# A two-layer language-model tower on one core: feature products of the linear attention in two side-by-side halves, its other matmuls spread over more places, and the exponent's clip split between two engines

### Which function is being tuned?

```python
def _compute_features(z, omega, quad_nodes, quad_weights):
    nrm = jnp.linalg.norm(z, axis=-1, keepdims=True)
    zn = z / jnp.maximum(nrm, 1e-12)
    proj = jnp.einsum('bhtd,rhdm->rbhtm', zn, omega)
    poly = proj ** 2 * inv_sqrt_m
    exp_arg = jnp.clip(proj * sqrt_2s - s, -20.0, 20.0)
    prf = jnp.exp(exp_arg) * inv_sqrt_m
    fused = poly * prf * sqw
    ...
# _forward, causal over each sequence of 256:
qkv = x @ w_qkv.T + b_qkv
qf = _compute_features(q, ...); kf = _compute_features(k, ...)
ctx = einsum('bhtf,bhtfd->bhtd', qf, cumsum(kf * v))
den = max(einsum('bhtf,bhtf->bht', qf, cumsum(kf)), 1e-6)
out = (ctx / den) @ w_out.T + b_out
```

### Which lines change?

A unit's feature product becomes two matmuls, each with half of the contraction rows (64) and half of the columns (256), into two banks; the weights of query and key are laid out in blocks of four heads so that each half finds its rows, on the host. One of the two shared fill banks is given up for that, so in the steady state every fill goes through one bank, in smaller pieces spread over more units, each taken out a unit later. The router makes its logits with tokens on the partitions, in a free corner of a score bank, and no longer turns them; the ranks lie in such a corner too. ScalarE now makes a Relu of (20 - argument) from both banks, the Square, and then the Exp of (20 - that) from SBUF; VectorE's clip and product become one instruction that also has the lower bound. In the opening VectorE weighs and adds the rows that ScalarE weighed and GpSimd added. Layer norm scales of two pairs are computed together where both are due.

```diff
-    F_BANK, A_BANKS, AV_BANK = c.bank[0], 2, c.bank[6]
+    F_BANKS, F_PARTS, A_BANKS, AV_BANK = (c.bank[0], c.bank[1]), c.ps[:, 0:2, 0:T], 2, c.bank[6]
-    E = (c.bank[1], c.bank[7])
+    BOTH, ONE = (c.bank[7], c.bank[1]), (c.bank[7], c.bank[7])
...
+    def prepare_banks(j):
+
+        return BOTH if first(j) else ONE
...
+    def corner(u, n):
+
+        return c.bank[A_BANKS + 2 * (u % 2)][:, 3 * P:3 * P + n]
...
-                pe.wait_ge(s["zT_ready"], (j + u // UNITS) * 4 + p * 2 + g // HALF + 1)
-            pe.wait_ge(s["ex_ready"], freed(j, u))
+                all_turned = DC * 2 if first(j) and u == 0 else p * 2 + g // HALF + 1
+                pe.wait_ge(s["zT_ready"], (j + u // UNITS) * 4 + all_turned)
+            pe.wait_ge(s["bounded"], freed(j, u))
             pe.wait_ge(s["pr2_ready"], freed(j, u))
-            pe.matmul(F_BANK, c.omega[:, g, :], zT[parity(q, u)][:, p, g // HALF, :],
-                      start=True, stop=True).then_inc(s["f_made"], 1)
-
-        def scores(j, u):
+            at = g // 2 % 2 * T
+            for part in two:
+                r = slice(BLOCK * HD * part, BLOCK * HD * (part + 1))
+                ins = pe.matmul(F_BANKS[part][:, 0:T], c.omega[r, g, :],
+                                zT[parity(q, u)][r, p, g // HALF, at:at + T], start=True, stop=True)
+            ins.then_inc(s["f_made"], 1)
...
+        def scores(j, u, corner_work=None):
+            if corner_work is not None:
+                corner_work()
...
-        def turn_x(j):
-            pe.wait_ge(s["x_ready"], j + 1)
-            if not first(j):
-                pe.wait_ge(s["zT_ready"], j * 4)
-            for p in two:
-                turn_tiles(pe, c, E[p], xn[:, p * TT:(p + 1) * TT], DC).then_inc(s["x_turned"], 1)
-
-        def make_qk(j, p):
-
-            for t in two:
-                if p == 0:
-                    pe.wait_ge(s["xT_ready"], turn(j, t))
-                else:
-                    pe.wait_ge(s["qk_ready"], j * 4 + t + 1)
+        def turn_x(j, p):
+
+            pe.wait_ge(s["x_ready" if p else "x_part"], j + 1)
+            if p and not first(j):
+                pe.wait_ge(s["xT_ready"], turn(j, 0))
+            turn_tiles(pe, c, prepare_banks(j)[p], xn[:, p * TT:(p + 1) * TT], DC).then_inc(s["x_turned"], 1)
+
+        def make_qk(j, p, t):
+
+            bank = prepare_banks(j)[t]
+            if p == 0 and t == 0:
+                pe.wait_ge(s["xT_ready"], turn(j, 0 if first(j) else 1))
+            elif not first(j):
+                pe.wait_ge(s["qk_ready"], j * 4 + 2 * p + t)
+            elif p == 0:
+                pe.wait_ge(s["xT_ready"], turn(j, 1))
+            else:
+                pe.wait_ge(s["qk_ready"], t + 1)
+            for k in range(DC):
+                ins = pe.matmul(bank, xT[p][:, k, t * P:(t + 1) * P], c.wqkvT[:, k, 0:2 * D],
+                                start=k == 0, stop=k == DC - 1)
+            ins.then_inc(s["qk_made"], 1)
...
-        def router(j):
+        def router(j, out):
 
             pe.wait_ge(s["x2T_ready"], turn(j, 1))
-            for p in two:
+            for n in range(PT):
+                t = n % TT
                 for k in range(DC):
-                    ins = pe.matmul(E[0][0:EXP, p * T:(p + 1) * T], c.gateT[:, k, :], x2T[p][:, k, :],
-                                    start=k == 0, stop=k == DC - 1)
-            ins.then_inc(s["lT_made"], 1)
-
-        def turn_logits(j):
-            wait_apart(pe, c.passed, s["lT_ready"], j + 1)
-            for n in range(PT):
-                ins = pe.transpose(E[1][:, n * EXP:(n + 1) * EXP], lT_of(j)[:, n * P:(n + 1) * P],
-                                   c.ident[0:EXP, 0:EXP])
+                    ins = pe.matmul(out[:, n * EXP:(n + 1) * EXP], x2T[n // TT][:, k, t * P:(t + 1) * P],
+                                    c.gateT[:, k, :], start=k == 0, stop=k == DC - 1)
             ins.then_inc(s["l_made"], 1)
 
...
+                in_corner = None
+                if place and u == 2:
+                    def in_corner():
+                        ranks(j - 2, corner(u + 2, (PT + 1) * EXP))
+                if finish and prepare and u == 15:
+                    def in_corner():
+                        router(j - 1, corner(u + 2, PT * EXP))
                 if u + 2 < UNITS or prepare:
-                    scores(j, u + 2)
-                if finish and u + early == 15:
-                    turn_logits(j - 1)
+                    scores(j, u + 2, in_corner)
...
+                if prepare and u in (0, 1, 2):
+                    make_qk(j + 1, (u + 1) // 2, (u + 1) % 2)
+                if prepare and u in (3, 4):
+                    make_v(j + 1, u - 3)
+                if finish and u == 5:
...
+                if finish and u in (5, 6):
+                    spread_dens(j - 1, u - 5)
+                if finish and u in (7, 8):
+                    project(j - 1, 1 - q, u - 7)
...
+                if prepare and u in (9, 10, 11):
+                    turn_z(j + 1, (u - 9) // 2, (u - 9) % 2, finish)
...
+        def parts_of(ap):
+            return ap[:].rearrange("p (b t) -> p b t", b=2)
+
         def feature_parts(j, u):
             act.wait_ge(s["f_made"], made(j, u))
             act.wait_ge(s["feat_ready"], freed(j, u))
-            act.activation(ex[u % RING][:], F_BANK, ACT.Exp, scale=c.f_scale[:], bias=c.f_shift[:])\
+            act.activation(parts_of(ex[u % RING]), F_PARTS, ACT.Relu, scale=c.f_scale[:], bias=c.f_shift[:])\
+                .then_inc(s["bounded"], 1)
+            act.activation(parts_of(pr2[u % RING]), F_PARTS, ACT.Square, scale=c.f_weight[:])\
+                .then_inc(s["pr2_ready"], 1)
+            act.wait_ge(s["bounded"], made(j, u, "bounded"))
+            act.activation(ex[u % RING][:], ex[u % RING][:], ACT.Exp, scale=-1.0, bias=c.f_top[:])\
                 .then_inc(s["ex_ready"], 1)
...
-            act.activation(pr2[u % RING][:], F_BANK, ACT.Square, scale=c.f_weight[:]).then_inc(s["pr2_ready"], 1)
...
         def features(j, u):
 
             dve.wait_ge(s["ex_ready"], made(j, u, "ex_ready"))
-            dve.tensor_scalar(ex[u % RING][:], ex[u % RING][:], EXP_LO, EXP_HI, ALU.max, ALU.min)\
-                .then_inc(s["clipped"], 1)
-            dve.wait_ge(s["clipped"], made(j, u))
             dve.wait_ge(s["pr2_ready"], made(j, u, "pr2_ready"))
             dve.wait_ge(s["a_made"], freed(j, u))
-            dve.tensor_tensor(feat[u % RING][:], ex[u % RING][:], pr2[u % RING][:], ALU.mult)\
+            dve.scalar_tensor_tensor(feat[u % RING][:], ex[u % RING][:], EXP_LO, pr2[u % RING][:], ALU.max, ALU.mult)\
                 .then_inc(s["feat_ready"], 1)
...
+        def add_weighted(j):
+
+            dve.wait_ge(fetched, (j + 1) * (16 * 2 * PT))
+            for k in two:
+                for n in range(PT):
+                    hn = pair_tiles(c.h, j, n)
+                    step(dve.scalar_tensor_tensor(hn, yrow[:, k * PT + n:k * PT + n + 1, :],
+                                                  gate_now[:, k * PT + n:k * PT + n + 1], hn, ALU.mult, ALU.add))
+                step.wait()
+            dve.sem_inc(s["weighted"], 2 * PT)
+            dve.sem_inc(s["rows_summed"], 1)
+            dve.sem_inc(s["h_summed"], 1)
 
...
+                    if u == 4:
+                        add_weighted(1)
+                    if u == 5:
+                        summed(1)
+                        statistics(1, COMING)
...
-        add_experts(1)
...
-                if opening and u in (2, 3):
-                    weigh(1, u - 2)
...
+    turned = np.arange(2 * D).reshape(2, HEADS // BLOCK, BLOCK, HD).transpose(1, 0, 2, 3).reshape(-1)
+    turned = np.concatenate([turned, np.arange(2 * D, 3 * D)])
+    out["w_qkvT"], out["b_qkv"] = of["L1_attn_w_qkv"][turned].T, of["L1_attn_b_qkv"][turned]
...
     out["b1T"] = of["L0_ffn_b1"].reshape(-1, P).T
     omega = of["L1_attn_omega"]
     blocks = np.zeros((P, HEADS // 2, 2, 2, NF // 2), omega.dtype)
     for h in range(HEADS):
-        at = HD * (h % 8)
         g, hh = head_unit(h)
-        blocks[at:at + HD, g, hh] = omega[:, h].transpose(1, 0, 2)
+        for part in range(2):
+            at = BLOCK * HD * part + HD * (h % BLOCK)
+            blocks[at:at + HD, g, hh] = omega[:, h].transpose(1, 0, 2)
     out["omega"] = blocks.reshape(P, -1)
     return out
 

```

More of the change, by code:

```diff
@@ new lines, in make_v @@
+        def make_v(j, p):
+            bank = prepare_banks(j)[p]
+            if first(j):
+                pe.wait_ge(s["qk_ready"], 3 + p)
+            elif p == 0:
+                pe.wait_ge(s["qk_ready"], j * 4 + 4)
+            else:
+                pe.wait_ge(s["v_ready"], turn(j, 0))
+            for t in range(TT):
+                for k in range(DC):
+                    ins = pe.matmul(bank[:, t * D:(t + 1) * D], xT[p][:, k, t * P:(t + 1) * P],
+                                    c.wqkvT[:, k, 2 * D:3 * D], start=k == 0, stop=k == DC - 1)
+            ins.then_inc(s["v_made"], 1)
```

(220 more changed lines are left out.)

405 lines of the change are left out of this document (177 added, 228 removed).

### What does the profiler show before the change?

One profiled execution on the slowest core, in us unless ns is written; L12 is line 12 of the kernel. 1 busy time (PEld: TensorE's weight loads), 2 busy tenths in 40 slices (PEclk: granted clock), 3 DMA queues, 4 the chain that ended last, 5 costly groups with the idle time before them and its releaser, 6 DMA issues.

```text
span 1502.7 us, 25659 instructions
## 1 busy us (share of the span) xinstructions
PE 1404.5 (93%) x7898; PEld 954.1 (63%) x7899; DVE 765.9 (51%) x2369; ACT 643.6 (43%) x1286; POOL 464.4 (31%) x505
## 2 busy tenths in 40 slices
PE   7999998999999999999978999998999999799994
PEld 6888887666676676667634555555555565466663
DVE  5466666400000010000356788887879787556554
ACT  1343433312212211222355665756475656454553
POOL 5436523220000000002156342433434121127655
PEclk9999999999999999999999999999999999899998
DMA  6401101434423422423011310101012012225331
GB/s 233 107 19 48 35 28 39 152 112 134 128 87 113 149 87 91 166 92 102 15 50 33 130 43 30 43 29 44 29 43 71 1 54 103 85 57 169 90 89 39
DMA packets 74288, 119.04 MB, mean 79 GB/s; under 512 B 10114, under 2 KB 56945, under 8 KB 73042
## 3 DMA queue, kind: packets, MB, share of 16 engines
q1 hardware_dynamic: 58754, 81.14, 17.4%
q0 software_dynamic: 15440, 36.73, 7.4%
HBM read 81.91 MB, written 41.07 MB: 82 GB/s over the span
## 4 chain that ended last, share of the span: by engine, by line
PE 75%; DVE 11%; issue 6%; ACT 5%; DMA 1%; POOL 1%; SPq 1%; DVEq 0%; ACTq 0%; POOLq 0%
PE banks L1612 15%; PE banks L1601 14%; PE banks L1400 5%; PE banks L525 4%; PE banks L1689 4%; PE banks L1703 4%; PE banks L1435 4%; PE banks L1459 4%; PE banks L1412 3%; PE banks L542 2%; PE banks L583 2%; PE banks L593 2%; PE banks L551 2%; PE banks L1468 1%; PE banks L1501 1%
## 5 line engine op out<-in xcount | busy, mean ns | idle before, releaser
L1612 PE MATMUL banks<-lin_w_area,all_big 128*128 128x256 f32 x1024 | 225.7, 381 | 2.4 <-ACT all_big L1905 1.1
L1601 PE MATMUL banks<-lin_xT_area,lin_w_area 128*128 128x512 f32 x512 | 223.6, 594 | 2.6 <-ACT lin_xT_area L1914 1.5
L1905 ACT ACTIVATE all_big<-banks,all_b1T 128x512 f32<-128x512 f32 x128 | 87.7, 687 | 319.9 <-PE banks L1601 319.8
L1612 PEld LDWEIGHTS banks<-lin_w_area,all_big 128*128 128x128 f32 x1024 | 193.7, 190 | 32.2 <-issue 5.6
L1601 PEld LDWEIGHTS banks<-lin_xT_area,lin_w_area 128*128 128x128 f32 x512 | 97.0, 190 | 117.4 <-issue 92.7
L1766 ACT ACTIVATE lin_w_area<-banks,all_f_shift,all_f_scale 128x512 f32<-128x512 f32 x128 | 99.8, 779 | 142.3 <-PE banks L1400 140.9
L2310 DVE TENSOR_TENSOR lin_y_area<-banks,lin_b_area 128x256 f32<-128x256 f32 x64 | 27.2, 425 | 195.7 <-PE banks L1612 195.7
L1326 POOL DMA_DIRECT2D out_moe<-lin_y_area x16 | 12.3, 768 | 367.4 <-issue 367.4
L2064 DVE TENSOR_TENSOR lin_w_area<-lin_w_area 128x512 f32<-128x512 f32 x128 | 113.3, 885 | 9.8 <-ACT lin_w_area L1768 6.4
L1412 PEld LDWEIGHTS banks<-lin_w_area 64*128 64x128 f32 x512 | 40.9, 186 | 120.6 <-issue 93.4
L2306 DVE COPY lin_xT_area<-banks 128x512 f32<-128x512 f32 x15 | 10.4, 692 | 202.9 <-PE banks L1590 202.9
(11 more groups left out here) (348 smaller groups left out, 2550.0 us busy)
## 6 DMA issues: line engine op xcount, KB each, us to landing
lin_w_area<-in_L_ffn_W_dram SPq DMA_DIRECT2D x32, 1024.0 KB, 7.4
rows_moe<-lin_w_area SPq DMA_DIRECT2D x8, 1024.0 KB, 12.4
lin_x_area<-rows_moe SPq DMA_DIRECT2D x16, 512.0 KB, 9.2
out_moe<-lin_y_area POOLq DMA_DIRECT2D x16, 512.0 KB, 8.6
lin_xn<-rows_moe SPq DMA_DIRECT2D x39, 128.0 KB, 2.2
all_big<-in_L_ffn_expert_w_dram SPq DMA_DIRECT2D x8, 512.0 KB, 7.6
lin_y_area<-all_h SPq DMA_DIRECT2D x8, 512.0 KB, 3.4
lin_late_area<-in_L_ffn_expert_w_dram SPq DMA_DIRECT2D x8, 512.0 KB, 6.0
```

What stands on the lines that cost most here:

```text
L1601: ins = pe.matmul(H_BANKS[n % 2], W1[q][:, k, n * P:(n + 1) * P], mxT[q][:, k, :], start=k == 0, stop=k == DC - 1)
L1612: ins = pe.matmul(Y_BANKS[t % 2][:, 0:D], hT[q][:, k, t * P:(t + 1) * P], W2[q][:, k, :], start=k == 0, stop=k == HC - 1)
L1905: act.activation(hT[q][:, n, :], H_BANKS[n % 2], ACT.Gelu, bias=c.b1T[:, bass.ds(e * HC + n, 1)])\
```

### What were the times without the change?

| | before |
|---|---|
| time, median of 3 runs | 1503.68 us (1501.98 to 1505.98) |
| the profiled execution: its time, its span | 1504.3 us, 1502.7 us |
| mean granted TensorE clock | 0.982 of full speed |
| busy over the span: TensorE, VectorE, ScalarE, GpSimd | 93%, 51%, 43%, 31% |
| linear attention, 860 to 1220 us (83 units): TensorE, VectorE, ScalarE busy | 339.6, 294.0, 219.9 us of 360 |
| opening, 780 to 820 us: TensorE, VectorE, ScalarE busy | 30.8, 28.0, 20.1 us of 40 |

### What happened to the run time?

Change in run time: -0.56%.

The changed kernel took 1497.1 us (median of 5 runs, 1493.97 to 1499.02) beside 1504.1 us for the kernel before on the same chip. The ratio is 0.9944, with a 95% interval of 0.9927 to 0.996. By the ratio the change is worth 8 us, where 52 were forecast.

A forecast was written before the change was run, and what follows sets the result against it. TensorE, busy 339.6 of 360 us, was taken to bound the linear attention. The terms 46 + 8 + 5 + 5 - 12 = 52 us took 1503.7 to 1452 us, with a range of 1424 to 1482.

The forecast's parts named there:

- the product halves: Linear attention: two 256-column halves take 0.43 to 0.57 us instead of 0.86 in each of 128 units, saving 46 us.
- fewer waits: Linear attention: smaller pieces taken out a unit later remove about half of TensorE's 17.7 us mask and rank waits, 8 us.
- the router and the opening: Router without turned logits and the opening's additions free of the ScalarE-GpSimd handover: perhaps 5 us saved each.
- 12 given back to ScalarE: Linear attention: ScalarE's third pass, bursty fills and products waiting for Relu and Square to read their banks cost 12 us.
- TensorE is busy 339.6 of 360 us: Linear attention: TensorE bounds it, so its savings come off the time while VectorE (294.0) and ScalarE (219.9) keep up.
- VectorE's lost clip: Linear attention: VectorE loses about 0.5 us a unit and stays below TensorE; no term in the sum.
- 86% of busy time for ScalarE: Linear attention: the third pass lifts ScalarE from 220 to about 275 us of a stage that may become 320.

The follow-up runs named there:

- both late engines eased: Against the changed kernel, ScalarE's third pass left out and GpSimd's additions cut to 8 of 256 columns: 1464.4 us; also with halves one after the other: 1489.4 us.

### Why was the prediction wrong?

The forecast was 1452 us from 1503.7: 46 us off for the product halves, 18 for fewer waits, the router and the opening, and 12 given back to ScalarE. 8 us came of 52. The direction was right, but by luck in good part: with VectorE's clip put back in place of ScalarE's third pass the kernel took 1503.3 us (ratio 0.9981), hardly less than before, so most of the 8 us hang on the move of the clip, which the forecast had counted as a loss.

**The main cause: what TensorE no longer had to do came back as waiting and as half clock (1.2 of 2.4 GHz).** The forecast read "TensorE is busy 339.6 of 360 us" as "what TensorE loses is lost from the time, as long as the other engines keep up". They did not keep up. The saving itself was sized well: from the first mask of the linear attention to the last (VectorE masks the scores once in each of the 128 units), TensorE's work at full speed fell by 42 us, 40 of them by the halves, for which 46 were forecast. But TensorE's idle time rose from 36.7 to 51.7 us and the full-speed time that the granted clock lacked from 5.1 to 22.2, so that the stretch shortened only from 532.5 to 522.7. Undoing the halves alone in the changed kernel gave back nearly all of both (idle 37.5, missing 5.1) and cost only 10 us (ratio 1.0009 against 0.9944).

Whom TensorE waited for differs from unit to unit. Of the 16 units that two sequences, a pair, go through, those from 5 to 11 had the same length with and without the halves, 24.2 and 23.9 us: VectorE's queue paces them; there, from 1002.9 to 1022.8 us, its longest idle time was 0.36 us. Putting VectorE's clip back for the third pass lengthened just these seven, to 29.0 us. Units 12 to 15 are ScalarE's: it works there almost without a gap, and leaving out its third pass shortened them from 16.7 to 13.8 us. Unit 4 is VectorE held up by GpSimd, as it was before the change (7.7 us): with GpSimd's additions cut short it fell from 7.8 to 4.1 us. Only in units 0 to 3 did TensorE itself set the pace, idle for 0.1 of 20.7 us; they had been 18.5 us long, as the new order lays more of the projections for the next pair into them.

With the third pass left out and the additions cut short the halves were worth 24 us (0.973 against 0.989). That shows that the two stalls hid part of the saving. In the traces of these two kernels the stretch from the first mask to the last shortens by 26 of the 40 us; 10 went into more idle time (21.0 against 30.9 us) and 3 into clock (3.4 against 6.8). Which engine those last waits come from was not tested.

**The clip was sized with the wrong sign.** ScalarE's third pass was put at 12 us and VectorE's lost clip at nothing, as neither engine was the bound. Leaving the third pass out took 29 us off; VectorE's own clip in its place cost 34. A good half of either price is clock: leaving the pass out lowered TensorE's missing full-speed time from 22.2 to 3.4 us and its idle time from 51.7 to 39.0, and VectorE's clip raised them to 25.6 and 54.7. Moving the clip was therefore a gain of 6 us with the halves, and of 11 without them (1.008 against 1.0009), the difference of two large costs. The forecast's 86% of busy time for ScalarE was an average: its other work, taking results out of the shared bank and the layer norms, is bunched in units 11 to 15, and there, from 1020.9 to 1038 us, it was at 100%.

**The rest of the change was to bring 18 us and cost 12.** With clip and halves both undone the kernel took 1519.8 us, ratio 1.008. The smaller pieces did not remove waits: the wait for ranks went, but with one bank the output projection waited 10.6 us for VectorE's addition, and the first four units of a pair took 20.9 us instead of 18.5 with the clip put back. The router without turned logits took 1.9 us of the chain where it and the turning had taken 2.1. In the opening TensorE's idle time in 780 to 820 us fell from 9.2 to 6.4 us, but the granted clock of that stretch from 0.96 to 0.83, and the first pair took 66.8 us instead of 67.9. The traced execution of the kernel with clip and halves undone is 17.6 us longer than that of the kernel before: 9.0 between the first mask and the last (541.5 and 532.5 us), 8 of them more idle time of TensorE; 3.0 just ahead of the first mask, as in the kernel with the halves alone undone; 3.4 in the stages ahead of the linear attention, where the kernels are the same, and 2.2 behind it. So of the 12 us about 8 are waits in this stage.

Undone one after the other, the parts are +12 us for the rest, -11 for the clip and -10 for the halves, which is the -8 measured, by construction and but for rounding. The shares depend on the order: in the other one the halves bring 15 (1.008 against 0.9981) and the clip 6.

**The clock took about as much as the waits, and stood nowhere in the forecast.** After waits such as the one of 2.02 us the granted clock fell to 0.5, which is 1.2 of 2.4 GHz; the first values of unit 5 then took 0.50 and 0.40 us instead of 0.34 and 0.20. From the first mask to the last this cost 17 us more than before the change, and over the execution the missing full-speed time rose from 27 to 43 us. In all three pairs of kernels that differ in the halves alone, the one with the halves had the lower mean clock: 0.971 against 0.978, 0.967 against 0.976 with VectorE's clip put back, 0.977 against 0.981 with both late engines eased. Of nine kernels traced, the two with the most idle time in this stretch, 51.7 and 54.7 us, also lack the most clock, 22.2 and 25.6. So part of what the halves save, the clock takes back. That it fell because of the waits is read from these traces and was not tested by itself, and how the 31 us of waiting and half clock that undoing the halves gave back would divide if one of the two were held fixed was not isolated.

### What carries over to other kernels?

A busy share of 94% over many units does not say that the engine sets the pace of each: list the length of every unit and test whose work lengthens it, since VectorE, busy for 309.6 of 460 us of the changed kernel (830 to 1290 us), worked without a gap of over 0.36 us for several units running. When work moves from one engine to another, price it in the units where the receiver's other work is bunched. An engine that is sped up behind others that are late waits, and on TensorE the waits were followed by stretches at half clock, so that in these traces a stall cost twice. Add up idle time and missing clock for each variant before naming a cause.

### What did the hardware show that was not expected?

VectorE's instructions stretched when they ran beside GpSimd's. A tensor_scalar on 128x4 and a tensor_tensor on 128x32 took 1.85 and 2.35 us during GpSimd's two tensor_tensor of 2.37 and 2.35 us, each ending within 0.1 us of GpSimd's, and 0.17 and 0.18 us when those were cut short. The feature product, 0.68 us elsewhere, took 1.89 beside GpSimd's scaling of the query and key rows:

```profile
1008.14 4.27 POOL L1277 TENSOR_TENSOR lin_late_area<-lin_late_area,lin_rn 128x1024 f32<-128x1024 f32 x2 [3.35 <-DVEq L2253]
1008.73 1.89 DVE L2156 SCALAR_TENSOR_TENSOR lin_w_area<-lin_w_area 128x512 f32<-128x512 f32 x1
```

The Trainium skill's page "SBUF — State Buffer", section "Who interferes with whom", says that VectorE in a two-port mode contends with GpSimd, where the one that issues first holds the shared port pair for its whole instruction and the other is blocked, and that a VectorE instruction with two SBUF inputs contends with a GpSimd instruction that reads SBUF. The trace agrees, with 1.85 and 2.35 against 0.2 us.

The Trainium skill's page "ScalarE: Activation LUTs", section "Rules for kernel authors", advises to leave Relu, max and min to VectorE, with a figure for bf16. Here, in float32, the two engines were nearly equal in price: the whole kernel was 6 us slower with both bounds on VectorE than with the upper one on ScalarE, so the measurement decides against the rule in this case, by little.

Two product halves on 64 rows each, of 256 columns, ran wholly side by side: in the unit at 1057.58 us they started 0.01 us apart, and the scores followed 0.54 us later, where the undivided product took 0.95. What was lost lies at the entry: behind a 512-column matmul on 128 rows the first half started after 0.52 us, where the next such matmul starts after 0.43, and the halves' second pass came 0.32 us after the first, not 0.21. The scores before the change show the same 0.52 behind the product. From the first values of one unit to those of the next, in units in which TensorE never waited and had its full clock, the halves therefore saved, against the kernel with the halves one after the other, 0.53 us with no other matmuls in the unit (2.71 to 2.18), 0.33 behind a projection (4.43 to 4.10), and 0.03 where the router's or the ranks' matmuls on 128 rows stand between product and scores (4.78 to 4.75, 4.79 to 4.76). Moving those out from between the two would be worth trying; no run did.
